# First load of y without fc1's last three chunks, which fc2's first two tiles read from the activation buffers

## The diff under test

The first load of y takes 29 of the 32 chunks and waits for the store of chunk 28 and the ones before it in its place; it is issued within fc1's loop, between the stores of chunks 30 and 31. In fc2's tiles 0 and 1 the matmuls of chunks 29, 30 and 31 read ScalarE's buffers `yst` instead of `ybuf`. `tf` moves from the memory of `yst` to that of fc1's weight buffers `w1t` (RH), and VectorE's wait for the three stores becomes one for fc1's last matmul. The other loads of y keep their waits.

```diff
@@ -185,7 +185,7 @@
     ybuf = [at("ybuf0", NFC * 256, BF16, RK), at("ybuf1", NFC * 256, BF16, RA),
             at("ybuf2", NFC * 256, BF16, RA + 16384)]
     xt = [at(f"xt{i}", D, F32, RI + 4096 * i) for i in range(2)]
-    tf = [at(f"tf{i}", D, F32, RF + 4096 * i) for i in range(2)]
+    tf = [at(f"tf{i}", D, F32, RH + 4096 * i) for i in range(2)]
 
     with ExitStack() as es:
         def sem(name):
@@ -920,6 +920,23 @@
         while put_off:
             step()
 
+        t_y, t_z = {}, {}
+        t_s_free, t_z_free, t_o_out, t_fin, t_xt, t_sd = {}, {}, {}, {}, {}, {}
+
+        def load_y(g):
+            i = g % 3
+            if g == 0:
+
+                SP.wait(t_dv[len(jobs) - 1], t_ys[NFC - 4])
+                t_y[g] = SP.dma(sl_y[i], ybuf[i][:, 0:256 * (NFC - 3)], y_d[0:128, 0:256 * (NFC - 3)])
+                return
+            if g < 3:
+                SP.wait(t_c1[NFC - 1])
+            else:
+                SP.wait(t_z[2 * (g - 3) + 1])
+            SP.wait(t_ys[NFC - 1], t_ys[NFC - 2], t_ys[NFC - 3])
+            t_y[g] = SP.dma(sl_y[i], ybuf[i][:], y_d[128 * g:128 * (g + 1), :])
+
 
         t_silu, t_ys = {}, {}
         ring = [ps[i][:, 512 * j:512 * (j + 1)] for i in (0, 1) for j in (0, 1)]
@@ -971,24 +988,12 @@
                 t_ring[k] = SC.tick((lambda k, f, tg: lambda e: e.activation(
                     yst[f % 3][:, 512 * tg:512 * (tg + 1)], ring[k], AF.Silu, bias=b1[:, f:f + 1]))(k, f, tg))
             t_c1[f] = tok
+            if f == NFC - 1:
+                load_y(0)
             SP.wait(t_ring[k])
             t_ys[f] = SP.dma(sl_ys[f % 3], bass.AP(y_d, 256 * f, [[NFC * 256, 128], [128 * NFC * 256, 8], [1, 256]]),
                              fap(yst[f % 3], [[256, 8], [1, 256]]))
 
-
-        t_y, t_z = {}, {}
-        t_s_free, t_z_free, t_o_out, t_fin, t_xt, t_sd = {}, {}, {}, {}, {}, {}
-
-        def load_y(g):
-            i = g % 3
-            if g == 0:
-                SP.wait(t_dv[len(jobs) - 1])
-            elif g < 3:
-                SP.wait(t_c1[NFC - 1])
-            else:
-                SP.wait(t_z[2 * (g - 3) + 1])
-            SP.wait(t_ys[NFC - 1], t_ys[NFC - 2], t_ys[NFC - 3])
-            t_y[g] = SP.dma(sl_y[i], ybuf[i][:], y_d[128 * g:128 * (g + 1), :])
 
         def load_xt(t):
             SP.wait(t_fin.get(t - 2), t_h[NCH - 1])
@@ -1015,7 +1020,7 @@
             PE.wait(t_y[g], t_w2, t_dv[len(jobs) - 1], t_z_free.get(t - 2), f_free[0], f_free[1])
             u = t % 2
             xx, ff = xt[u], tf[u]
-            VE.wait(t_xt[t], t_o_out.get(t - 2), t_ys[NFC - 1], t_ys[NFC - 2], t_ys[NFC - 3])
+            VE.wait(t_xt[t], t_o_out.get(t - 2), t_c1[NFC - 1])
             tok = VE.tick(lambda e: e.tensor_scalar(ff[:], xx[:], mv[:, 2 * t:2 * t + 1], r1[:, t:t + 1],
                                                     ALU.subtract, ALU.mult))
             VE.wait(tok)
@@ -1024,10 +1029,14 @@
                 lo, hi = 512 * hf, 512 * (hf + 1)
                 for f in range(NFC):
                     wt = w2a if f < 16 else w2b
-                    fn = (lambda f, wt, lo, hi: lambda e: e.matmul(
-                        z[:, lo:hi], ybuf[i][:, 256 * f + 128 * (t % 2):256 * f + 128 * (t % 2) + 128],
+                    if g == 0 and f >= NFC - 3:
+                        yy = yst[f % 3][:, 128 * t:128 * (t + 1)]
+                    else:
+                        yy = ybuf[i][:, 256 * f + 128 * (t % 2):256 * f + 128 * (t % 2) + 128]
+                    fn = (lambda f, wt, lo, hi, yy: lambda e: e.matmul(
+                        z[:, lo:hi], yy,
                         wt[:, 1024 * (f % 16) + lo:1024 * (f % 16) + hi],
-                        start=(f == 0), stop=(f == NFC - 1)))(f, wt, lo, hi)
+                        start=(f == 0), stop=(f == NFC - 1)))(f, wt, lo, hi, yy)
                     if f < NFC - 1:
                         PE.do(fn)
                     else:
@@ -1049,7 +1058,6 @@
                 SP.wait(tok)
                 t_o_out[t] = SP.dma(sl_o[u], out_d[128 * t:128 * (t + 1), lo:hi], ff[:, lo:hi])
 
-        load_y(0)
         load_xt(0)
         load_xt(1)
         load_y(1)
```

## What the kernel has to compute

```python
xn = layernorm(x)                        # x: 8 x 2048 x 1024, no scale or shift
s  = attention(xn, Wq, Wk, Wv, Wo)       # causal, 16 heads of 64, rope
h  = layernorm(xn) * ln_gamma + ln_beta
y  = silu(h @ dequant(fc1_q, fc1_scales) + fc1_bias)      # 2048 x 4096 per core
z  = y @ dequant(fc2_q, fc2_scales) + fc2_bias            # 2048 x 1024 per core
out = x + s * silu(xn + 0.5 * z)
```

## Where the time went without the edit

| what | value |
|---|---|
| time, median of 3 runs (lowest to highest) | 1064.66 us (1059.84 to 1067.92) |
| the profiled execution's own time | 1056.01 us |
| its span (slowest core, core 0); all cores | 1054.5 us; 1045.2 to 1054.5 us |
| busy: TensorE, ScalarE, VectorE | 939.7 us (89%), 494.0 us (47%), 421.7 us (40%) |
| share of TensorE and of DMA in the chain that ended last | 75%, 5% |
| fc2's matmuls (L1027), busy with w2a and with w2b | 116.9 and 115.1 us |
| TensorE's idle time before fc2 that ends with a load of y: cores 0, 1, 3, 4, 7 | 8.4, 6.3, 8.3, 8.8, 6.8 us |
| loads of y from issue to landing, min, median, max of 8 | 9.1, 9.8, 21.6 us |

### Profiler output for the unedited kernel

The page is one execution under the profiler, slowest core; times in us unless marked ns, Lnnn a source line. Parts: engine busy times, 40 slices in busy tenths (PEclk is TensorE's granted clock), DMA queues, the critical chain, the costliest instruction groups (busy, mean ns, idle before and its releaser), DMA issues.

```text
span 1054.5 us, 14999 instructions; the slowest of 8 cores (1045.2 to 1054.5 us)
## 1 busy us (share of the span) xinstructions
PE 939.7 (89%) x5380; PEld 419.5 (40%) x5465; DVE 421.7 (40%) x668; ACT 494.0 (47%) x632; POOL 18.9 (2%) x42
## 2 busy tenths in 40 slices
PE   3657889989899889977799999999969999999997
PEld 1344333433443335322234444444424444444443
DVE  4555556566645765464720111000013333333333
ACT  6562767777787667777864433433300000000000
POOL 1000000000000000000000000000000000000000
PEclk9989999999999999998899999999989999999999
DMA  9904976547664655456239999774283243414111
GB/s 248 270 17 137 184 213 175 202 121 194 175 230 147 163 151 183 166 190 195 87 130 254 297 288 303 165 155 124 79 282 123 85 150 130 145 55 150 58 63 41
DMA packets 89289, 172.09 MB, mean 163 GB/s; under 512 B 7920, under 2 KB 45952, under 8 KB 87936
## 3 DMA queue, kind: packets, MB, share of 16 engines
q1 hardware_dynamic: 81168, 162.13, 48.1%
q0 software_dynamic: 8048, 8.98, 6.7%
HBM read 133.91 MB, written 37.76 MB: 163 GB/s over the span
## 4 chain that ended last, share of the span: by engine, by line
PE 75%; ACT 7%; issue 6%; DVE 6%; DMA 5%; POOL 0%; SPq 0%; DVEq 0%; ACTq 0%; POOLq 0%
PE ps L1027 21%; PE ps L960 21%; PE ps L795 11%; PE ps L347 6%; PE ps L745 5%; PE ps L1002 5%; PE ps L386 5%; ACT pb L766 5%; DMA wv<-wv 3%; DMA ybuf<-y_spill 1%; ACT linv L813 1%; DVE raw L356 1%; DVE swp L474 1%; DMA swp<-raw 1%; ACT linv L815 1%
## 5 line engine op out<-in xcount | busy, mean ns | idle before, releaser
L766 ACT ACTIVATE pb<-ps,negub 128x1024 bf16<-128x1024 f32 (+1 forms) x320 | 299.1, 982 | 99.1 <-PE ps L745 96.0
L960 PE MATMUL ps<-xn,w1t 128*128 128x512 bf16 x1003 | 219.9, 379 | 1.2 <-issue 0.2
L971 ACT ACTIVATE yst<-ps,b 128x512 bf16<-128x512 f32 x128 | 87.8, 687 | 130.8 <-PE ps L960 130.8
L960 PEld LDWEIGHTS ps<-xn,w1t 128*128 128x128 bf16 x1024 | 100.1, 98 | 120.7
L1042 ACT ACTIVATE tf<-tf 128x512 f32<-128x512 f32 x32 | 20.1, 629 | 268.8 <-DVE tf L1038 268.8
L1027 PE MATMUL ps<-w2a,ybuf 128*128 128x512 bf16 x502 | 116.9, 384 | 9.0 <-DMA ybuf<-y_spill 8.4
L347 PE MATMUL ps<-xn,wqk 128*128 128x512 bf16 x414 | 110.5, 386 | 7.1 <-issue 3.2
L1027 PE MATMUL ps<-w2b,ybuf 128*128 128x512 bf16 x500 | 115.1, 379 | 0.6
L745 PE MATMUL ps<-qk,qk 64*128 64x512 bf16 (+3 forms) x640 | 98.5, 358 | 18.0 <-ACT pb L766 16.9
L795 PE MATMUL ps<-pb,v_tm 128*64 128x512 bf16 (+3 forms) x640 | 94.1, 370 | 19.4 <-DVE pb L777 13.9
L795 PE MATMUL ps<-pb,ones 128*64 128x512 bf16 (+3 forms) x640 | 90.6, 362 | 0.0
(11 more groups left out here) (84 smaller groups left out, 616.4 us busy)
## 6 DMA issues: line engine op xcount, KB each, us to landing
dqi<-fc_q SPq DMA_DIRECT2D x64, 512.0 KB, 5.7
dqs<-fc_scales SPq DMA_DIRECT2D x64, 512.0 KB, 7.3
y_spill<-yst SPq DMA_DIRECT2D x32, 512.0 KB, 6.1
ybuf<-y_spill SPq DMA_DIRECT2D x8, 2048.0 KB, 9.8
w_deq<-dqo SPq DMA_DIRECT2D x48, 256.0 KB, 3.0
xbuf<-x SPq DMA_DIRECT2D x16, 512.0 KB, 12.1
w1t<-w_deq SPq DMA_DIRECT2D x32, 256.0 KB, 6.5
xt<-x SPq DMA_DIRECT2D x16, 512.0 KB, 4.4
```

The costliest lines, as they stand in the source:

```text
L766: tok = SC.tick(lambda e: e.activation(fap(p, [[512, 2], [1, n]], offset=off), fap(z, [[512, 2], [1, n]], offset=off), AF.Exp, bias=negub[ ...
L960: fn = (lambda k, fc, f, tg: lambda e: e.matmul(ring[k], w1t[f % 4][:, 128 * fc:128 * (fc + 1)], xn[:, S * fc + 512 * tg:S * fc + 512 * (t ...
L971: t_ring[k] = SC.tick((lambda k, f, tg: lambda e: e.activation(yst[f % 3][:, 512 * tg:512 * (tg + 1)], ring[k], AF.Silu, bias=b1[:, f:f + ...
```

## Measured

New time over old: 0.9897, so faster.

| | before | after |
|---|---|---|
| time, median of 6 runs (lowest to highest) | 1061.71 us (1059.84 to 1067.92) | 1050.51 us (1047.03 to 1058.88) |
| ratio, with 95% interval | | 0.9897 (0.9857 to 0.9938) |
| profiled execution: time, span | 1056.01 us, 1054.5 us (core 0) | 1056.29 us, 1054.7 us (core 2) |
| spans of all cores in it | 1045.2 to 1054.5 us | 1037.3 to 1054.7 us |
| TensorE idle before fc2 until y landed | 5.8 to 8.8 us, on all 8 cores | none on any core |

The kernel became faster by about 1%, 11.2 us between the medians. The last line of the table is taken per core from the first start of an output projection's matmul to the last start of an fc2 matmul, and it is where the change acts.

The account below looks back on a forecast made before the run. TensorE was taken to bound the kernel around the change; 8.4 us of pause and 2.2 us of slow clock make 10.6 us on the slowest core, nearly all showing: 1064.66 - 10.4 = 1054.3 us, range 1048 to 1061.

Parts of the forecast that it names:

- The sum: Between fc1 and fc2 on the slowest core: 8.4 + 2.2 = 10.6 us saved, nearly all of it showing in the time.
- 8.4 us of pause: TensorE's wait before fc2 for the first load of y: the whole 8.45 us should go.
- 2.2 us of slow clock: fc2's first 16 matmuls after the pause, at granted clock 0.66: 5.85 us against 3.62 for the next 16.
- the likeliest case: Whole kernel's time within 1% of before: chance 0.51, against 0.46 for faster and 0.03 for slower by over 1%.
- The landing of the load: First load of y, issued at about 754.7 us, takes 10.05 us and lands 4 us before TensorE wants it.
- the danger: First load among the stores takes 21.6 us, holds up last store and x, stalls VectorE: 1067 us.
- The move of tf: Costs nothing on this path, as tf's new place is free when fc1's matmuls end.

## Review

### Why the prediction was right

**The main cause.** TensorE stood idle between fc1 and fc2 for 5.8 to 8.8 us on all eight cores, until the first load of y had landed, and this load waited for the last three stores. The change issues the load 6.4 us ahead of the last store, and the pause is gone on every core. The time from the first output projection to the last fc2 matmul fell from 285.9 us (mean of the cores) to 276.0. With the load alone put back behind fc1's loop and behind the stores, it was 285.3 us, and the kernel took 0.9982 (0.9944 to 1.0019) of its old time; with the change it takes 0.9897 (0.9857 to 0.9938).

**The sum.** It was put at 8.4 us of pause and 2.2 us of slow clock on the slowest core, 10.6 together, with 10.4 taken off the time: 1054.3 us. The profiled slowest cores show 10.9 us from the output projections to the end of the span. Over all cores of the kernel before, the pauses have a mean of 7.4 us, and the first 16 matmuls of fc2 take 5.6 to 6.6 us, on the mean 2.3 more than the 3.62 at a clock of 1.00; their sum, 9.7 us, is nearly all of the 9.9 us by which the stage became shorter on the mean. So both terms were right. The time came out at 1050.51 us, 11.2 us less than before by the medians; 3.0 of the 3.8 us between it and the forecast are there because the kernel before measured 1061.71 us over six runs and not 1064.66. A gain just short of 1% was the likeliest case; the measured ratio lies just beyond it, and its interval has both, so that the time of the whole can't tell 9.9 us from 11.2.

**The clock.** That the pause also costs TensorE's clock was read from two neighbouring groups, 5.85 us for the first 16 matmuls of fc2 and 3.62 for the next 16, and a granted clock of 0.66 in that stretch, between its two levels, 1.2 and 2.4 GHz. It held. After the change both groups take 3.62 us at 1.00. With 28 extra matmuls in the pause of the old kernel, and the load issued as late as ever, the first 16 took 3.61 or 3.62 us on seven of eight cores, with the DMA engines as busy as before (a share of 1.05 on core 0, 1.00 before), and the stage became 2.1 us shorter on the mean. The Trainium skill, in "TensorE: Matmul & The Clock Gate" (Part 1: The HAM clock gate), says that the array is at 1.2 GHz when it has been idle and at 2.4 GHz when kept at work; the trace agrees with the direction, with 0.66 behind a pause of 8.45 us and 1.00 without one.

**The landing of the load: right in kind, off in size.** The prediction had the load land 4 us before TensorE wants it, at the same 10.05 us as before. It takes 9.1 to 12.5 us on the eight cores, where the larger load took 7.8 to 10.1 before; two stores are now under way beside it, though that they are the reason was not tried by itself. On core 2 it lands at 766.38 + 11.4 = 777.8 us, 1.7 us before fc2's first operands are read (779.5); on core 1 the same sum leaves 0.7 us. It was enough everywhere, but the margin was between a sixth and all of what had been reckoned.

**What was to be the danger.** The first load might have taken 21.6 us and held up the last store and x. The last store did slow down, from 4.5 to 5.6 us on the eight cores to 5.7 to 7.8, and on the slowest core x for the first tile was there 2.7 us after fc2's first matmul instead of 1.3 (782.47 - 779.75 and 778.59 - 777.25). Neither is on the path: VectorE's work waits for the end of the first half of fc2's tile, 7 us in. The load itself never took over 12.5 us.

**The move of tf.** It was called free, and it is: with it, the smaller load and the buffers kept, and only the load late, the stage stayed within 0.6 us of the old one on the mean.

**Which part of the change does it.** Leaving out the wait for the last stores without moving the load forward brought the stage to 282.2 us; that is 3.1 us of the 9.9 for the wait (285.3 us with it, at the same place), and 0.6 for all the rest of the change. Leaving out the last chunks makes it possible to be early; being early in SyncE's program brings the larger part, 6.1 us. The Trainium skill, in "DMA: Bandwidth & Descriptors" (Two DMAs through the same engine are not ordered), says that a DMA that reads what another wrote must wait for that one's completion, even on the same queue. No run here shows stale data; it is why chunks that are read from `yst` must leave the load, for the wait to go.

### What to carry to other kernels

Where a stage reads back what the stage before has just stored, as fc2 does here, only its last pieces are late: let those be read from where they still lie, and issue the load of the rest inside the loop, ahead of the last store, not behind it. Look for the cost of a pause of TensorE twice, once as idle time and once in the matmuls behind it (7.4 and 2.3 us here): compare the first group after the pause with the next. Judge a gain of 1% by the stage on every core (276.0 against 284.5 to 287.4 us here) and by several runs, because one core that loses 12.1 us elsewhere can hide it in a profile of the slowest core.

### What the runs showed of the hardware that was not expected

A shorter pause did not always keep the clock better. In the kernel with the load behind the loop and without the wait, core 1 paused for 3.26 us and core 6 for 2.73 us. Their timelines, core 1 and then core 6:

```profile
765.40 3.61 PE L1034 MATMUL ps<-w2a,ybuf 128*128 128x512 bf16 x16 [3.26 <-DMA ybuf<-y_spill]
```

```profile
769.26 5.28 PE L1034 MATMUL ps<-w2a,ybuf 128*128 128x512 bf16 x16 [2.73 <-DMA ybuf<-y_spill]
```

The longer pause left the matmuls behind it at full speed, the shorter one cost 1.7 us; the granted clock over the 6.8 us from fc2's first matmul was 1.00 and 0.75. So a pause of this size may or may not cost the clock, and cutting it short is not the same as ending it.

The slowest load of y came down with the change, from 20.2 to 22.4 us on the eight cores to 14.0 to 15.6. Before, three loads of 2 MB were issued within 2.0 to 3.2 us, behind each other; now the first has landed before the other two are issued, on every core.
